# A state-space scan and an eight-expert layer: broadcast DMA loads in place of pick matmuls, router weights applied to the input of the linear branch

## The diff under test

- delta and delta*x are stored to DRAM once per chunk, and each group of 8 rows is loaded back with a DMA that writes every row to 16 partitions: 128 loads of 128 x 512 floats. The `decay` and `inp` matmuls, the `pick` matrices and the fp32r halves are gone; ScalarE takes the exponential in place in the loaded tile, and VectorE multiplies the loaded tile by B, which stays in a PSUM bank of its own.
- The router's weights are transposed, stored to DRAM as 8 rows per chunk and loaded back as one row on all partitions, 32 loads. GpSimd multiplies them into h2 ahead of `lin`, which becomes one f32 matmul where it was three in fp32r.
- All 16 `down` products of a chunk gather in one PSUM bank, one 512-column f32 matmul each; ScalarE scales by gb, TensorE transposes back (`yT`), VectorE adds to x once per chunk.
- The convolution of chunks 1 to 3 is four f32 matmuls with diagonal matrices. Chunk 0's stays on VectorE.
- h has 16 tiles, so that the state carries over without a copy. The softplus of chunks 1 to 3 and parts of the router's arithmetic move to GpSimd. The order of the pieces on every engine is written anew, with a list for SyncE, which issues the loads.

Cut to its core:

```diff
+ND, NX, NW, NHC, NHW, NSU, NU = 7, 6, 4, 7, 3, 4, 4
+PA, PD = 2, 3
...
+    "sp": """
+        dst:0 xst:0 bc:0*3 bx:0*6 bc:0 bx:0 bc:0*3 bx:0 bc:0*2 bx:0 bc:0 bx:0 bc:0 bx:0 bc:0 bx:0 bc:0 bx:0 bc:0 dst:1
+        bx:0 bc:0 xst:1 bx:0 bc:0 bx:0 bc:1 bx:1 bc:1 bx:1 dst:2 bc:1 xst:2 bx:1 bc:1 bx:1 bc:1 bx:1 bc:1 bx:1 bc:1
...
+        norm1:0 proj:0 gate:0 b:0 c:0 z:0 norm1:1 conv:1 norm1:2 conv:2 z:1 sum:0 z:2 c:1 sum:0 norm1:3 gate:1 sum:0
...
+        lin:1 down:1 lin:1 down:1 lin:1 up:2 down:1 sum:3 down:1 up:2 lin:2 yT:1 up:2 lin:2 down:2 up:2 lin:2 down:2
+        up:2 lin:2 down:2 sum:3 up:2 lin:2 attn:3 down:2 up:2 lin:2 down:2 up:2 lin:2 down:2 norm2:3 up:2 lin:2
+        logits:3 down:2 up:2 lin:2 down:2 up:2 lin:2 down:2 wT:3 up:2 lin:2 down:2 up:2 lin:2 down:2 up:2 lin:2 down:2
+        up:2 lin:2 down:2 up:2 lin:2 down:2 lin:2 down:2*2 up:3 lin:3 yT:2 up:3 lin:3 up:3 down:3 lin:3 up:3 down:3
+        lin:3 up:3 down:3 lin:3 up:3 down:3 lin:3 up:3 down:3 lin:3 up:3 down:3 lin:3 up:3 down:3 lin:3 up:3 down:3
+        lin:3 up:3 down:3 lin:3 up:3 down:3 lin:3 up:3 down:3 lin:3 up:3 down:3 lin:3 up:3 down:3 lin:3 up:3 down:3
+        lin:3 down:3*2 yT:3""",
     "act": """
...
+        xc = sb("xc", [P, 2, TC])
...
+        h = sb("h", [P, NG, max(TC, 512)])
+        hc = sb("hc", [P, NHC, TC])
+        diag = sb("diag", [P, TAPS, P])
...
+        p_act = [bank(f"p_act{i}") for i in range(PA)]
+        p_dve = [bank(f"p_dve{i}") for i in range(PD)]
...
+                w = SZ[c]
+                if kind == "dst":
+                    sp.wait_ge(s["delta_ready"], c + 1)
+                    sp.dma_start(d_scr[c, :, 0:w], delta[:, 0:w]).then_inc(s["delta_out"], 16)
+                if kind == "xst":
+                    sp.wait_ge(s["dx_ready"], c + 1)
+                    sp.dma_start(dx_scr[c, :, 0:w], dx[:, 0:w]).then_inc(s["dx_out"], 16)
+                if kind == "bc":
+                    g = GROUPS[k]
+                    sp.wait_ge(s["delta_out"], 16 * (c + 1))
+                    if n >= ND:
+                        sp.wait_ge(s["scanned"], n - ND + 1)
+                    src = d_scr[c, g * GC:(g + 1) * GC, 0:w].rearrange("(n i) t -> n i t", n=1)
+                    sp.dma_start(decay[:, n % ND, 0:w], src.to_broadcast([NS, GC, w])).then_inc(
+                        s[f"dec_in{n % ND}"], 16)
+                if kind == "bx":
+                    g = GROUPS[k]
+                    sp.wait_ge(s["dx_out"], 16 * (c + 1))
+                    if n >= NX:
+                        sp.wait_ge(s["mixed"], n - NX + 1)
+                    src = dx_scr[c, g * GC:(g + 1) * GC, 0:w].rearrange("(n i) t -> n i t", n=1)
+                    sp.dma_start(dxb[:, n % NX, 0:w], src.to_broadcast([NS, GC, w])).then_inc(
+                        s[f"dxb_in{n % NX}"], 16)
+                if kind == "wst":
+                    sp.wait_ge(s["act_free"], evicted(("wT", c, 0)))
+                    sp.dma_start(w_scr[c, :, 0:w], wT[:, 0:w]).then_inc(s["wT_out"], 16)
+                if kind == "wb":
+                    e = c * NE + k
+                    sp.wait_ge(s["wT_out"], 16 * (c + 1))
+                    if e >= NW:
+                        sp.wait_ge(s["h2w_ready"], e - NW + 1)
+                    src = w_scr[c, k:k + 1, 0:w]
+                    sp.dma_start(wrow[:, e % NW, 0:w], src.to_broadcast([P, w])).then_inc(
+                        s[f"wrow_in{e % NW}"], 16)
+                if kind == "out":
+                    sp.wait_ge(s["added"], c + 1)
+                    sp.dma_start(chunk(out, c), chunk(x, c)).then_inc(s["out_done"], 16)
             sp.wait_ge(s["out_done"], 16 * NC)
-
...
                     exp_table()
+                    act.wait_ge(s["act_set"], 3)
+                    act.wait_ge(s[f"dec_in{n % ND}"], 16 * (n // ND + 1))
+                    g = GROUPS[k]
+                    slot = decay[:, n % ND, 0:w]
+                    nc.scalar.activation(slot, slot, ACT.Exp, scale=neg_a[:, g:g + 1]).then_inc(s["decayed"], 1)
...
+                    dve.wait_ge(s[f"dxb_in{n % NX}"], 16 * (n // NX + 1))
+                    dve.wait_ge(s["b_full"], c + 1)
+                    turn = bank_turn[piece]
+                    if turn >= PD:
+                        dve.wait_ge(*released(bank_order[turn - PD]))
+                    dve.tensor_tensor(bank_of(piece)[:, 0:w], dxb[:, n % NX, 0:w], p_b[:, 0:w],
+                                      ALU.mult).then_inc(s["mixed"], 1)
                 if kind == "scan":
...
-                        dve.wait_ge(s["hc_ready"], n - QB + 1)
-                    dve.tensor_tensor_scan(h[:, k % QB, :], decay[:, n % ND, :], bank_[:], state[:, k:k + 1],
+                    dve.wait_ge(s["decayed"], n + 1)
+                    if c > 0:
+                        dve.wait_ge(s["scanned"], n - NG + 1)
+                        dve.wait_ge(s["hc_ready"], n - NG + 1)
+                        first = h[:, k, SZ[c - 1] - 1:SZ[c - 1]]
+                    else:
+                        if k >= NG - NE * H // 512:
+                            dve.wait_ge(s["w_lo"], NE * H // 512)
+                        dve.wait_ge(s["dve_set"], 1)
+                        first = zeros[:]
+                    dve.tensor_tensor_scan(h[:, k, 0:w], decay[:, n % ND, 0:w], bank_[:, 0:w], first,
                                            ALU.mult, ALU.add).then_inc(s["scanned"], 1)
-                if kind == "carry":
...
+                if kind == "yT":
+                    dve.wait_ge(s["x2_ready"], c + 1)
+                    dve.tensor_tensor(chunk(x, c), chunk(x, c), full(piece)[:, 0:w], ALU.add).then_inc(s["added"], 1)
...
+                if kind == "h2w":
+                    e = c * NE + k
+                    pool.wait_ge(s[f"wrow_in{e % NW}"], 16 * (e // NW + 1))
+                    pool.wait_ge(s["act_free"], evicted(("norm2", c, 0)))
+                    if e >= NHW:
+                        pc, pk = (e - NHW) // NE, (e - NHW) % NE
+                        pool.wait_ge(s["dve_full"], dve_turn["lin", pc, HE * pk + HE - 1] + 1)
+                    pool.tensor_tensor(h2w[:, e % NHW, 0:w], h2[:, c % 2, 0:w], wrow[:, e % NW, 0:w],
+                                       ALU.mult).then_inc(s["h2w_ready"], 1)
...
+                if kind == "conv":
+                    bank_ = act_bank(piece)
+                    pe.wait_ge(s["diag_ready"], 2 + TAPS)
+                    pe.wait_ge(s["act_free"], evicted(("norm1", c, 0)))
+                    for t in range(TAPS):
+                        ins = pe.matmul(bank_[:, 0:w], diag[:, t, :], chunk(hT, c, t), start=(t == 0),
+                                        stop=(t == TAPS - 1))
+                    ins.then_inc(s["act_full"], 1)
...
+                    e = c * NE + k // HE
+                    bank_ = dve_bank(piece)
+                    if n == 0:
+                        pe.wait_ge(s["w1_in"], 16)
+                    pe.wait_ge(s["h2w_ready"], e + 1)
+                    pe.matmul(bank_[:, 0:w], w1[:, k * P:(k + 1) * P], h2w[:, e % NHW, 0:w], start=True,
+                              stop=True).then_inc(s["dve_full"], 1)
...
+                    if k == 0 and c > 0:
+                        pe.wait_ge(s["yT_ready"], c)
+                    if n == 0:
+                        pe.wait_ge(s["mod_ready"], 1)
+                    pe.wait_ge(s["multiplied"], n + 1)
+                    pe.matmul(p_out[:, 0:w], wo[:, k, :], hid[:, n % NU, 0:w], start=(k == 0),
+                              stop=(k == NH - 1)).then_inc(s["down_done"], 1)
+                if kind == "yT":
+                    bank_ = dve_bank(piece)
+                    pe.wait_ge(s["yT_ready"], c + 1)
+                    for j in tiles:
+                        ins = pe.transpose(bank_[:, j * P:(j + 1) * P], yT[:, j * P:(j + 1) * P], ident)
+                    ins.then_inc(s["dve_full"], 1)
```

More of the change, by code:

```diff
@@ L28 @@
 P = 128
-TC = 512
-NC = 4
-JT = TC // P
+L = 2048
+SZ = (512, 512, 512, 512)
+NC = len(SZ)
+TC = max(SZ)
+OFF = [sum(SZ[:c]) for c in range(NC + 1)]
+TILES = [o // P for o in OFF]
 D = 128
@@ L53 @@
 N_SMALL = 65
[L55 to L59, removed]
+M_WD, M_WG, M_WO = 0, 128, 256
+N_DENSE = 384
+N_MOD = 6 * D
+K_ID, K_SUM, K_IOTA = 0, 128, 256
+N_CONST = 264
 GROUPS = [(k % QB) * (NG // QB) + k // QB for k in range(NG)]
 ORDER = {
-    "pe": """
[L80 to L99, removed]
-    "act": """
[L101 to L110, removed]
-    "dve": """
[L112 to L131, removed]
-    "pool": """
[L133 to L138, removed]
-}
@@ L152, in pieces, with program, turns @@
         for _ in range(int(count or 1)):
-            k = sum(p[:2] == (kind, int(c or 0)) for p in found)
-            found.append((kind, int(c or 0), k))
-    return found
[L158 to L164, removed]
-    act_turn = turns(ACT_KINDS)
-    dve_turn = turns(DVE_KINDS)
+            k = sum(p[:2] == (kind, int(c)) for p in found)
+            found.append((kind, int(c), k))
```

(183 more changed lines are left out.)

584 lines of the change are left out of this document (279 added, 305 removed).

## The program it belongs to

```python
x = L0_attn_x                                  # (1, 2048, 128)
sa, ca, ga, sb, cb, gb = mod(L0_c, L0_wmod)    # six rows of 128
h = layernorm(x) * (1 + ca) + sa
xc = silu(causal_conv4(h, conv_w) + conv_b)
delta = softplus(xc @ Wd.T + bd)
Bm, Cm = xc @ Wb.T, xc @ Wc.T                  # 16 states
def step(h, inputs):                           # over 2048 tokens, 128 x 16 states
    h = exp(A * dt) * h + dt * x_t * b_t
    return h, einsum('bdn,bn->bd', h, c_t)
x = x + ga * ((y * sigmoid(h @ Wg.T + bg)) @ Wo.T + bo)
h = layernorm(x) * (1 + cb) + sb
weights = softmax of the top 2 of (h @ gate_kernel), 0 for the other 6 experts
out = einsum('blnh,nhe->blne', silu(h @ w0) * (h @ w1), wo)   # 8 experts, H = 256
x = x + gb * einsum('blne,bln->ble', out, weights)
```

## Where the time went without the edit

| | |
|---|---|
| time, median of 3 runs | 321.82 us (319.78 to 323.83) |
| span of the profiled execution | 319.8 us |
| TensorE matmul busy | 260.8 us (82%) |
| VectorE busy | 261.0 us (82%) |
| ScalarE busy | 181.6 us (57%), 37 table loads among it |
| GpSimd busy | 171.4 us (54%) |
| VectorE, sums of some groups | scaled parts 21.9, conv 16.6, fp32r halves 14.7, state copies 9.2 us |
| TensorE, `decay` and `inp` matmuls | 28.2 and 32.2 us |
| DMA | 6.31 MB in all, mean 20 GB/s |

### One profiled run, no edit

One profiled execution on the slowest core, in us unless ns is written; L12 is line 12 of the kernel. 1 busy time (PEld: TensorE's weight loads), 2 busy tenths in 40 slices (PEclk: granted clock), 3 DMA queues, 4 the chain that ended last, 5 costly groups with the idle time before them and its releaser, 6 DMA issues.

```text
span 319.8 us, 4345 instructions
## 1 busy us (share of the span) xinstructions
PE 260.8 (82%) x1297; PEld 179.9 (56%) x1297; DVE 261.0 (82%) x479; ACT 181.6 (57%) x280; POOL 171.4 (54%) x145
## 2 busy tenths in 40 slices
...
DMA packets 1894, 6.31 MB, mean 20 GB/s; under 512 B 336, under 2 KB 592, under 8 KB 1488
## 3 DMA queue, kind: packets, MB, share of 16 engines
q1 hardware_dynamic: 1872, 6.03, 5.0%
...
## 4 chain that ended last, share of the span: by engine, by line
PE 31%; issue 25%; DVE 25%; POOL 10%; ACT 5%; DVEq 1%; POOLq 1%; ACTq 0%
PE p_out L845 8%; DVE h L558 7%; POOL hc L677 5%; DVE p_dve L548 4%; DVE hid L627 4%; PE p_lin L748 3%; PE p_dve L791 3%; POOL x L705 3%; PE p_lin L750 2%; PE p_lin L749 2%; PE p_y L801 2%; PE p_gate L748 2%; ACT L302 2%; PE p_gate L749 2%; PE p_gate L750 2%
## 5 line engine op out<-in xcount | busy, mean ns | idle before, releaser
L677 POOL TENSOR_TENSOR hc<-h,cb 128x512 f32<-128x512 f32 x64 | 86.2, 1359 | 57.7 <-DVE h L558 51.1
L426 ACT ACTIVATE silu_up<-p_gate 128x512 f32<-128x512 f32 x64 | 38.2, 598 | 77.7 <-PE p_gate L750 41.0
L558 DVE TENSOR_TENSOR_SCAN h<-decay,state,p_dve 128x512 f32<-128x512 f32 x64 | 79.8, 1267 | 0.8 <-DVE state L562 0.4
L705 POOL TENSOR_TENSOR x<-x,part 128x512 f32<-128x512 f32 x32 | 41.4, 1295 | 54.5 <-DVE part L636 54.2
L845 PEld LDWEIGHTS p_out<-wo,hid 128*128 128x128 f32 x512 | 61.6, 191 | 7.7 <-issue 5.4
L845 PE MATMUL p_out<-wo,hid 128*128 128x128 f32 x512 | 62.6, 275 | 3.1 <-DVE part L636 2.3
L627 DVE TENSOR_TENSOR hid<-silu_up,p_lin 128x512 f32<-128x512 f32 x64 | 43.4, 678 | 20.3 <-PE p_lin L750 20.0
L402 ACT ACTIVATE decay<-p_act,neg_a 128x512 f32<-128x512 f32 x64 | 42.3, 684 | 28.0 <-PE p_act L791 27.5
L791 PE MATMUL p_dve<-dx_r,pick 128*128 128x512 f32 x64 | 32.2, 518 | 23.7 <-issue 16.0
L302 ACT ACT_TABLE_LOAD x37 | 47.5, 1283 | 1.3 <-PEq L895 0.7
L548 DVE TENSOR_TENSOR p_dve<-p_dve,bb 128x512 f32<-128x512 f32 x64 | 43.3, 685 | 3.3 <-PE p_dve L791 3.3
...
## 6 DMA issues: line engine op xcount, KB each, us to landing
...
out_tokens<-x SPq DMA_DIRECT2D x4, 256.0 KB, 2.0
...
x<-in_x SPq DMA_DIRECT2D x1, 256.0 KB, 4.0
...
```

Of the source, the lines that this page charges most:

```text
L558: dve.tensor_tensor_scan(h[:, k % QB, :], decay[:, n % ND, :], bank_[:], state[:, k:k + 1], ALU.mult, ALU.add).then_inc(s["scanned"], 1)
L677: pool.tensor_tensor(hc[:, n % NHC, :], h[:, k % QB, :], cb[:, c % 2, :], ALU.mult).then_inc(s["hc_ready"], 1)
L705: pool.tensor_tensor(tiles, tiles, part[:, expert % 2], ALU.add).then_inc(s["added"], 1)
```

## A guess before measuring

The prediction took VectorE as the limit while scans run and TensorE after the last scan. It summed 190 us to the last attention output, 81 for 27 half experts and 5 for transposes and store to 276, predicting 275 us (258 to 300).

## On the chip

New time over old: 1.0097, so slower.

The changed kernel takes 325.2 us (322.9 to 328.1, 11 runs) against 321.8 us: the ratio is 1.0097, 95% interval 1.0069 to 1.0126. The prediction was 275 us.

What follows compares the result with a forecast made beforehand.

Steps and rivals of the forecast that it cites:

- VectorE is the limit while scans run: Scan part: VectorE sets the pace, 261.0 us busy of 319.8 before, its load put at 190 us after the change.
- The point at 190 us: Last chunk's attention output on VectorE: no sooner than 170 us plus 10 of start, with another 10 allowed: 190 us.
- They hide, if packets of 2 KB keep that rate: Scan loads: some 42 MB at 377 GB/s take 111 us, spread over more than 190, so they add no time.
- The strongest rival: Loads of 256 KB don't overlap: 160 at 2.0 us are 320 us, 390 us in all; chance of slower 0.07.
- TensorE's prices: Expert matmuls: fp32r product 0.40 us, three per `up`; 512-column f32 matmul 0.9 us; half expert 3.0 us.
- The part behind the last scan: TensorE after the last chunk's attention output: 27 half experts take 81 us, transposes and store 5.
- the forecast's sum: Whole kernel: 190 us to the last attention output, 81 for half experts, 5 for transposes and store: 276 us.

## Looking back

### Why the prediction was wrong

**The main cause.** While scans ran, VectorE was the limit of the old kernel (211.1 us busy in 223.8), and the change did take 49.5 us of its work away there. But the scan part got only 11.4 us shorter, because VectorE then idled 50.8 us where it had idled 12.7. What the scans read now came over DMA, 256 KB at a time and two loads per group, and from 34 to 84 us the DMA engines were 95% busy at 233 GB/s. With three quarters of the bytes of these loads left out after the first of each buffer and nothing else changed, the scan part ended 18.1 us sooner and the kernel took 306.3 us, against some 324 us for the changed kernel (1.0097 times the 320.6 us of the old one beside that run). That is about half of the idle time that was added; the other half is not shown by a run. And the remainder behind the last scan grew from 62.0 to 76.9 us, because TensorE had more work left there, at a higher price per piece. What the scan part gained, the remainder lost again: 11.4 less 14.9 us, 3.5 us to the bad, in the two profiles.

**"VectorE is the limit while scans run": right for the old kernel, wrong to carry over.** With one product in place of three in the linear branch, 30 us less for TensorE, the old kernel's scan part shortened by 3.0 us only. In the new kernel VectorE is at 76% there, and the same kind of cut brought 5.4 us. Neither engine alone paces it. The bytes of the loads do in part, as shown; that the waits in the fixed lists do the rest is argued from the traces and not shown. TensorE's granted clock in this part was 0.85 against 0.90 before, and no run says what that cost.

**The point at 190 us: the failed step.** The prediction put the attention output of the last chunk at 170 us of VectorE's work plus 20 of idle time. It came at 246.4 us, from 178.3 us of work and 68.1 of idle. The work was nearly right (8 us short); the idle time was sized by feeling and is 48 us off. The old kernel alone had 26.5 us of it ahead of the same point (13.8 in the first 34 us, 12.7 behind), so 20 us meant less idle time than before, with a round trip through DRAM added. Of the 48 us, 17.7 are the bytes of the loads (33.1 in place of 50.8 us idle from 34 us on when they are cut). The rest I can only name from the waits that stay when the bytes are cut: 9.2 us until the first load lands, 8.2 for the linear branch's products, 7.3 in three places ahead of the next chunk's delta, of which 3.4 end with a GpSimd step and the profile names nothing for 3.9. With all the bytes these were 9.0, 19.3 and 12.4 us, so they must not be added to the 17.7: the longest single wait for a product of the linear branch, 7.4 us, goes back through TensorE and a SiLU in ScalarE's list to decays that waited for their rows. No run takes one of these waits away alone, none changes the number of buffers or the lists, and so their share of the end time stays open.

**"They hide, if packets of 2 KB keep that rate": they did not keep it.** The prediction put nothing for the 42 MB of loads into its sum, as the old queue's 377 GB/s would move them in 111 us. The 377 GB/s came from loads of up to 1 MB in the old kernel's start. The broadcast loads of 256 KB ran at 233 GB/s from 34 to 84 us with the DMA engines 95% busy, so an estimate of 245 GB/s at full share, and of 171 us of queue time for 42 MB. That is less than the 212 us of the scan part, but the demand is not even: the DMA share was 0.95 from 34 to 84 us and 0.62 from 190 to 246 us. The loads need not be serial for that. The strongest rival in the prediction was that they would not overlap, at 2.0 us each (the time of a store of 256 KB), for 390 us in all; each took 5.1 us to land, yet they overlapped, and the kernel took 325.2 us.
The Trainium skill, DMA: Bandwidth & Descriptors, Rules for kernel authors, asks for 128 partitions and at least 1 MiB per DMA for the most bandwidth. The traces agree: 386 GB/s in the slice with the large loads, 216 to 285 in the busiest slices with those of 256 KB. No run here tells the size of a load from the length of its rows or from reading each row 16 times.

**TensorE's prices: the order of the two was reversed.** The prediction read 0.40 us from the mean of an fp32r product and so 1.2 us for three, against 0.9 for one f32 matmul. Successive fp32r products start 0.23 us apart, three are 0.70 us, and one f32 matmul of 512 columns is 0.86. So the forecast had the single f32 matmul about right and the three products 0.5 us too dear. The linear branch got 0.16 us dearer per half expert, not 0.3 cheaper, and `down` stayed at 0.86 us per half expert (16 records in 1.70 us per expert before). In the old kernel the swap alone cost time, 327.2 against 322.0 us. TensorE's busy sum fell by 20 us to 241, not to 185: the picks' 60 us of records go, but 16.7 us for the convolution's f32 matmuls, 5.2 us for the new transposes, some 10 us for the dearer linear branch and 3.9 us in `down` come, which leaves some 25 us; the last 5 us of the difference are not accounted for.
The Trainium skill, Perfetto Trace Analysis, Identifying the Most-Contended Engine, says that TensorE's matmul busy share is not a good measure of how close one is to roofline, because its instructions are pipelined. That busy records mislead is so in these traces as well: three records sum to 1.2 us and take 0.70.

**The part behind the last scan: 86 us forecast, 76.9 measured.** The count of 27 half experts was right, and each took 2.41 us (measured from one `down` to the next), not 3.0. Two errors lay in opposite directions: the half experts took 65 us where 81 were forecast, and what goes with them 12 where 5 were, so this term saved 9 us. What the sum never asked is what this part was before: 62.0 us, with 22 half experts at 2.25 us (0.70, 0.70 and 0.85). Set beside that, the new order adds 5 or 6 half experts and 0.16 us on each, and this is the 15 us that ate the gain. With three fp32r products back in the linear branch the part took 72.8 us, so 4.1 us of it are the price; the rest is left to the number of pieces, which no run changes. With one product for the linear branch the part fell to 62.2 us, as long as the old one.

**With both lightened** (a quarter of the bytes, and one product per linear piece, which is less than the old kernel's three) the kernel took 287.0 us, still 11 above the forecast's sum. The form of the sum, scan part plus remainder, describes both kernels; the terms for the loads and for idle time were wrong.
